# GpSimd clips the second result, and ScalarE adds its bias one step later

### What is the reference?

```python
def bconv3x3(x, w, stride=1):
    bx = binarize(x)
    bw = binarize(w)
    return jax.lax.conv_general_dilated(bx, bw, window_strides=(stride, stride), padding=[(1, 1), (1, 1)], ...)

x_act, x_idle = (x[:, :P], x[:, P:])
out = bn(bconv3x3(x_act, w1), ...)
out = hardtanh(out + x_act)
x_idle = x_idle + move0_bias[None, :, None, None]
out = channel_shuffle(jnp.concatenate([out, x_idle], axis=1))
x_act2, x_idle2 = (out[:, :P], out[:, P:])
out = bn(bconv3x3(x_act2, w2), ...)
out = hardtanh(out + x_act2)
x_idle2 = x_idle2 + move1_bias[None, :, None, None]
out = channel_shuffle(jnp.concatenate([out, x_idle2], axis=1))
```

### What was edited?

On VectorE, the whole-tile clip of the second result goes for images 0 to 29. GpSimd does it in two halves, the lower one after the lower sum and the upper one after the upper sum, and starts image n's only when VectorE has finished the first sum of image n+3, the last operation of a step. ScalarE adds the bias of that image one step later (image c-4 in step c), and its store goes out one step later too. In the queue of loads, the load of `pass` comes ahead of that of the main tile. The last two images keep their clips on VectorE, with a semaphore of their own.

```diff
--- before.py
+++ after.py
@@ -180,6 +180,8 @@
         low_summed = [sem(f"low_summed{k}") for k in (1, 2)]
         up_summed = [sem(f"up_summed{k}") for k in (1, 2)]
         clipped = [sem(f"clipped{k}") for k in (1, 2)]
+        clipped_low = sem("clipped_low")
+        clipped_half = sem("clipped_half")
         moved = sem("moved")
         lower_signs = sem("lower_signs")
         pass_added = sem("pass_added")
@@ -241,6 +243,8 @@
                 leaving = image(it, c - 1)
                 if leaving is not None:
                     load_mix(it, c - 1)
+                if image(it, c + 1) is not None and not (peeled and c + 1 < PASS_SLOTS // 2):
+                    load_pass(it, c + 1, reused=not peeled or c + 1 >= PASS_SLOTS)
                 ahead = c + AHEAD_AT_START - 1 if peeled and c < MAIN_SLOTS - AHEAD else c + AHEAD
                 if image(it, ahead) is not None and not (peeled and c == 0) and not (peeled and c < MAIN_SLOTS - AHEAD and ahead >= MAIN_SLOTS):
                     if peeled and ahead == MAIN_SLOTS - 1:
@@ -248,8 +252,6 @@
                         sp.wait_ge(s_signs[0], 1)
                         sp.wait_ge(s_signs[1], 1)
                     load_act(it, ahead, reused=not peeled or ahead >= MAIN_SLOTS)
-                if image(it, c + 1) is not None and not (peeled and c + 1 < PASS_SLOTS // 2):
-                    load_pass(it, c + 1, reused=not peeled or c + 1 >= PASS_SLOTS)
 
             for s in range(HIGH_SLOTS):
                 sp.wait_ge(high_out[s], 16 * (IMAGES // HIGH_SLOTS))
@@ -317,12 +319,12 @@
                 nc.vector.scalar_tensor_tensor(out=x_up, in0=bank_view(buffers(k, n)[0]), scalar=gain[:, k:k + 1], in1=x_up,
                                                op0=ALU.mult, op1=ALU.add).then_inc(up_summed[k], 1)
 
-            def clip(k, part, *sums):
+            def clip(k, part, *sums, signal=None):
                 for summed, n in sums:
 
                     dve.wait_ge(summed[k], n + 1)
                 nc.vector.tensor_scalar(part, part, high[:, k:k + 1], low[:, k:k + 1],
-                                        ALU.min, ALU.max).then_inc(clipped[k], 1)
+                                        ALU.min, ALU.max).then_inc(signal or clipped[k], 1)
 
 
             for k in (0, 1):
@@ -402,17 +404,15 @@
                     if in_halves(last):
 
                         sum_low(1, tile, last)
-                        clip(1, rows(tile, HROWS, HROWS), (low_summed, last))
+                        clip(1, rows(tile, HROWS, HROWS), (low_summed, last), signal=clipped_half)
                         sum_up(1, tile, last)
-                        clip(1, rows(tile, 0, HROWS), (up_summed, last))
+                        clip(1, rows(tile, 0, HROWS), (up_summed, last), signal=clipped_half)
                         continue
 
                     sum_up(1, tile, last)
                     sum_low(1, tile, last)
                 if ahead is not None:
                     scale_lower(ahead)
-                if last is not None:
-                    clip(1, tile[:, :], (low_summed, last), (up_summed, last))
                 if ahead is not None:
                     pack(0, ahead)
                 if now is not None:
@@ -557,27 +557,36 @@
                     act_engine.wait_ge(pass_in[slot], turn * 16 + 16)
                     nc.scalar.activation(pass_tile[slot][:, :], pass_tile[slot][:, :], ACT.Identity,
                                          bias=pass_add).then_inc(pass_added, 1)
-                if last is not None:
+                done = image(it, c - 4)
+                if done is not None and not in_halves(done):
+                    act_engine.wait_ge(clipped_low, done + 1)
+                    act_engine.wait_ge(clipped[1], done + 1)
+                    tile = main[main_slot(it, c - 4)[0]]
+                    nc.scalar.activation(tile[:, :], tile[:, :], ACT.Identity,
+                                         bias=clip_bias[:, 1:2]).then_inc(out_final, 1)
+                if in_halves(last):
+                    if last == IMAGES - 2:
+
+                        act_engine.wait_ge(out_final, ended(done))
+                        store_out(done, main_slot(it, c - 4)[0], 0, SIDE)
                     tile = main[main_slot(it, c - 3)[0]]
-                    parts = (rows(tile, HROWS, HROWS), rows(tile, 0, HROWS)) if in_halves(last) else (tile[:, :],)
-                    for part, done in enumerate(parts):
+                    for part, half in enumerate((rows(tile, HROWS, HROWS), rows(tile, 0, HROWS))):
                         if part == 1 and is_last(before):
 
                             round_low(1, before, reused=True)
-                        act_engine.wait_ge(clipped[1], ended(last, part))
-                        nc.scalar.activation(done, done, ACT.Identity,
+                        act_engine.wait_ge(clipped_half, ended(last, part) - (IMAGES - 2))
+                        nc.scalar.activation(half, half, ACT.Identity,
                                              bias=clip_bias[:, 1:2]).then_inc(out_final, 1)
-                        if in_halves(last):
-                            act_engine.wait_ge(out_final, ended(last, part))
-                            store_out(last, main_slot(it, c - 3)[0], (1 - part) * HROWS, HROWS)
+                        act_engine.wait_ge(out_final, ended(last, part))
+                        store_out(last, main_slot(it, c - 3)[0], (1 - part) * HROWS, HROWS)
                 if before is not None and not is_last(before):
                     round_low(1, before, reused=last is not None)
                 if leaving is not None:
                     act_engine.wait_ge(pass_added, leaving + 1)
                     store_pass(leaving, pass_slot(it, c - 1)[0])
-                if last is not None and not in_halves(last):
-                    act_engine.wait_ge(out_final, ended(last))
-                    store_out(last, main_slot(it, c - 3)[0], 0, SIDE)
+                if done is not None and not in_halves(done) and not in_halves(last):
+                    act_engine.wait_ge(out_final, ended(done))
+                    store_out(done, main_slot(it, c - 4)[0], 0, SIDE)
 
         @block.gpsimd
         def _(pool):
@@ -593,6 +602,19 @@
                 half = lanes[:, a * HALF:(a + 1) * HALF]
                 nc.gpsimd.affine_select(out=half, in_=half, compare_op=ALU.not_equal, fill=1.0,
                                         base=-a, pattern=[[-2, HALF]], channel_multiplier=1).then_inc(s_lanes, 1)
+
+            def clip_half(part, summed, n):
+                pool.wait_ge(summed[1], n + 1)
+                return nc.gpsimd.tensor_scalar(part, part, high[:, 1:2], low[:, 1:2], ALU.min, ALU.max)
+
+            pool.wait_ge(s_params, 1)
+            for n in range(IMAGES - 2):
+                tile = main[n % MAIN_SLOTS]
+                if n + 3 < IMAGES:
+
+                    pool.wait_ge(low_summed[0], n + 4)
+                clip_half(rows(tile, HROWS, HROWS), low_summed, n).then_inc(clipped_low, 1)
+                clip_half(rows(tile, 0, HROWS), up_summed, n).then_inc(clipped[1], 1)
 
 
 def kernel(x, L0_conv_w1, L0_conv_w2, L0_conv_bn1_gamma, L0_conv_bn1_beta, L0_conv_bn1_mean, L0_conv_bn1_var,
```

### What did one profiled run look like?

One profiled execution on the slowest core, in us unless ns is written; L12 is line 12 of the kernel. 1 busy time (PEld: TensorE's weight loads), 2 busy tenths in 40 slices (PEclk: granted clock), 3 DMA queues, 4 the chain that ended last, 5 costly groups with the idle time before them and its releaser, 6 DMA issues. The chain is left out here.

```text
span 529.5 us, 6991 instructions
## 1 busy us (share of the span) xinstructions
PE 457.8 (86%) x2616; PEld 253.9 (48%) x2616; DVE 495.2 (94%) x390; ACT 423.9 (80%) x227; POOL 1.3 (0%) x9
## 2 busy tenths in 40 slices
PE   4997988898888888988888899888888988888680
PEld 2454544455545454545444555454544554444340
DVE  5657999999999999999999999999999999999974
ACT  2564989888888898888889988888898888886644
POOL 0000000000000000000000000000000000000000
PEclk9899999999999999999999999999999999999886
DMA  8999888999999999999999999999999999988774
GB/s 308 430 370 340 326 328 315 409 419 421 416 424 432 420 427 413 424 427 413 423 427 426 427 404 413 429 421 415 427 427 424 423 407 433 423 315 315 279 322 182
DMA packets 24424, 206.81 MB, mean 391 GB/s; under 512 B 3296, under 2 KB 3296, under 8 KB 12512
## 3 DMA queue, kind: packets, MB, share of 16 engines
q1 hardware_dynamic: 12352, 103.95, 49.7%
q10 hardware_dynamic: 12064, 102.77, 45.9%
HBM read 103.95 MB, written 102.76 MB: 390 GB/s over the span
## 5 line engine op out<-in xcount | busy, mean ns | idle before, releaser
L433 PE MATMUL conv<-packed,signs 128*128 128x392 f16 x2304 | 413.7, 335 | 54.3 <-DVE main L317 41.9
L433 PEld LDWEIGHTS conv<-packed,signs 128*128 128x128 f16 x2304 | 223.6, 98 | 234.0 <-issue 66.2
L568 ACT ACTIVATE main<-main,t 128x3136 f32<-128x3136 f32 (+1 forms) x34 | 93.7, 2755 | 60.1 <-DVE main L324 60.1
L317 DVE SCALAR_TENSOR_TENSOR main<-conv,t,main 128x1568 f32<-128x1568 f32 x64 | 118.1, 1846 | 7.0 <-PE conv L443 7.0
L324 DVE TENSOR_SCALAR main<-main,t 128x3136 f32<-128x3136 f32 (+1 forms) x66 | 122.7, 1859 | 0.3
L309 DVE SCALAR_TENSOR_TENSOR main<-low_conv,t,main 128x1568 f32<-128x1568 f16 x64 | 118.0, 1843 | 1.9 <-ACT low_conv L503 1.9
L503 ACT ACTIVATE low_conv<-conv 128x1568 f16<-128x1568 f32 x64 | 93.8, 1466 | 16.6 <-PE conv L433 12.4
L549 ACT ACTIVATE high<-main,t 128x3136 f32<-128x3136 f32 x32 | 92.7, 2897 | 12.3 <-DVE main L324 12.3
L302 DVE TENSOR_TENSOR packed<-upper,lower 128x1680 f16<-128x1680 f16 x64 | 66.0, 1031 | 8.1 <-PE conv L433 4.5
L513 ACT ACTIVATE upper<-main,t 128x1624 f16<-128x1624 f32 x31 | 51.1, 1648 | 7.4 <-DMA main<-x 5.4
L443 PE MATMUL conv<-low_conv,unpack 128*128 128x392 f16 x256 | 52.8, 328 | 3.7 <-ACT low_conv L503 3.7
(11 more groups left out here) (39 smaller groups left out, 9.7 us busy)
## 6 DMA issues: line engine op xcount, KB each, us to landing
main<-x SPq DMA_DIRECT2D x31, 1568.0 KB, 12.5
out<-main ACTq DMA_DIRECT2D x30, 1568.0 KB, 12.2
pass<-x SPq DMA_DIRECT2D x32, 784.0 KB, 15.3
main<-x SPq DMA_DIRECT2D x32, 784.0 KB, 8.0
out<-high ACTq DMA_DIRECT2D x32, 784.0 KB, 9.3
out<-pass ACTq DMA_DIRECT2D x32, 784.0 KB, 8.2
out<-main ACTq DMA_DIRECT2D x4, 784.0 KB, 3.3
main<-w SPq DMA_DIRECT2D x2, 576.0 KB, 8.4
```

Source lines behind the costliest of these rows:

```text
L317: nc.vector.scalar_tensor_tensor(out=x_up, in0=bank_view(buffers(k, n)[0]), scalar=gain[:, k:k + 1], in1=x_up, op0=ALU.mult, op1=ALU.add). ...
L433: ins = nc.tensor.matmul(conv[b][:, chunk * BANK:chunk * BANK + CHUNK], signs[k][:, tap * P:(tap + 1) * P], window[:, :, 0:SIDE], start=(t ...
L568: nc.scalar.activation(done, done, ACT.Identity, bias=clip_bias[:, 1:2]).then_inc(out_final, 1)
```

### How long did it take before?

| | before |
|---|---|
| time, median of 3 executions | 531.12 us (531.12 to 534.17) |
| profiled execution, its own time | 531.57 us |
| its span | 529.5 us |
| VectorE busy | 495.2 us (94%) |
| TensorE busy | 457.8 us (86%) |
| ScalarE busy | 423.9 us (80%) |
| GpSimd busy | 1.3 us (0%) |
| HBM read, written | 103.95 MB, 102.76 MB: 390 GB/s over the span |

### Did it help?

The edit cost 9.7% of the run time.

| | before | after |
|---|---|---|
| time, median | 531.13 us | 583.27 us (581.11 to 586.73) |
| profiled execution, its own time | 531.57 us | 581.11 us |
| its span | 529.5 us | 579.3 us |
| VectorE busy | 495.2 us (94%) | 517.3 us (89%) |
| TensorE busy | 457.8 us (86%) | 468.8 us (81%) |

The changed kernel is slower, by a ratio of 1.097 (95% interval 1.090 to 1.105). That is 52 us, or 1.74 us for each of the 30 images whose second clip moved. VectorE has 30 instructions fewer (360 instead of 390), and yet it is busy 22 us longer.

A forecast was written before the change was run, and what follows sets the result against it. The prediction took VectorE as the bound, busy 59.59 of 60 us. 15.0 - 1.9 + 3.0 = 16.1 us per image adds 33 us over 30 images, 564 us; it forecast 556 us, range 522 to 610.

The forecast's parts named there:

- VectorE's fast operations: On VectorE, takes, first clip and two-SBUF-input sum, just when GpSimd's first half is released: expected held up by GpSimd's accesses.
- GpSimd's own cost: On GpSimd, second clip in halves: at 0.84 ns per element, at least 1.4 to 1.5 us each, two halves 3.0 us.
- VectorE's loss: On VectorE beside GpSimd's two half clips: it waits out all 3.0 us per image.
- 15.0 - 1.9 + 3.0 = 16.1 us: VectorE's time per image: 15.0 us before, less the removed 1.9 us clip, plus 3.0 us waiting for GpSimd; 564 us.
- The credit of 1.9 us: One whole-tile clip leaves VectorE: alone at most 1.9 us for each of 30 images, down to 13.1 us per image.
- the case that half of the clips is hidden under the sum out of PSUM: On VectorE, half of GpSimd's time is hidden under the PSUM sum: near 531 us.
- Transfers as a floor: DMA engines, busy share 1.01 at 422 GB/s, hold an image near 15 us, so little of the 1.9 us arrives.
- The later store: The store goes out one step later, shortening the transfers' lead: can only cost, no size given.

### Why was the prediction right and wrong?

**The main cause, foreseen.** The changed kernel is slower because GpSimd's clips hold up VectorE while they run. Two operations of VectorE pay for it: the lower take, which reads the signs of the lower half image out of the float32 tile, takes 2.29 instead of 1.06 us, and the pack behind it, which adds the signs of both halves out of SBUF, 2.31 instead of 1.03 us. The prediction said that GpSimd would hold up VectorE's fast operations and that the kernel would get slower. The runs show this cause outright: with GpSimd clipping an unread tile beside the unchanged kernel, the time rose from 530.85 to 583.8 us, as with the change (583.3 us); with GpSimd's clips cut to one column it fell to 532.4 us; with the full clips started beside the sums out of PSUM it was 536.0 us.

The Trainium skill ("SBUF — State Buffer", section "Who interferes with whom") says that a VectorE instruction in a two-port mode, or with two SBUF inputs, and a GpSimd instruction that reads SBUF exclude each other, and that one with a single SBUF input outside those modes doesn't contend. The traces agree: the float32 take and the two-input pack were stretched, the sum out of PSUM kept its 1,847 ns.

**Which operations are hit, right in part.** The prediction named the takes of both halves, the first clip (that of the first convolution's result, which stays on VectorE) and the sum with two SBUF inputs. The lower take was hit in nearly every step; the upper take and the first clip were longer by 0.14 and 0.15 us on average, and the sum with two SBUF inputs kept its 1,840 ns, as no GpSimd clip ran beside it in the steps read here. The pack, which the prediction did not name, carried nearly half of the loss.

**GpSimd's own cost, nearly right.** From two small rows, 0.84 ns per element, the prediction took at least 1.4 to 1.5 us for a half tile. Undisturbed it took 1.65 us. The two rows have 64 and 128 elements and differ in type too (float32 and bfloat16), so that they come this close is partly luck. VectorE's loss was put at 3.0 us per image; in the timeline it was 2.52 us (1.24 and 1.28), less than the 3.3 us of GpSimd's two clips.

**The step that failed: "15.0 - 1.9 + 3.0 = 16.1 us".** The credit of 1.9 us for the removed clip was taken whole, and the waits that VectorE meets once the clip is gone were put at nothing. The clean step before was 15.20 us; the changed one is 16.53 us at best, 1.33 us more, and 17.8 to 18.3 us in about every third step. Per image, from the mean lengths, counts and idle times between 100 and 400 us:

| VectorE, us per image | |
|---|---|
| clip taken away | -1.83 |
| lower take, packs, first clip and upper take longer | +1.10 + 1.10 + 0.15 + 0.14 = +2.49 |
| waits for TensorE ahead of the sum | +0.76 |
| waits ahead of pack and upper take | +0.24 |
| sum | +1.66 |

The sum answers to the 1.74 us per image of the measured times. Of the 1.83 us of credit, 1.00 us was turned into waits at once, mostly for TensorE. In the kernel before, the clip stood ahead of the pack and of the next sum out of PSUM (L324, L302 and L317 of that kernel; L443 are the last four of the twenty matmuls for which that sum waits):

```profile
305.16 1.91 DVE L324 TENSOR_SCALAR main<-main,t 128x3136 f32<-128x3136 f32 x1
...
305.89 0.82 PE L443 MATMUL conv<-low_conv,unpack 128*128 128x392 f16 x4
...
306.99 1.03 DVE L302 TENSOR_TENSOR packed<-upper,lower 128x1680 f16<-128x1680 f16 x1
...
307.93 1.85 DVE L317 SCALAR_TENSOR_TENSOR main<-conv,t,main 128x1568 f32<-128x1568 f32 x1
```

The matmuls ended at 306.71 and the sum began at 307.93, so at most 1.2 us of the clip's 1.83 could be won there, even with GpSimd costing nothing. That could have been read in the timeline before the change.

**A cost that the prediction lacked: TensorE's clock.** VectorE is late with the sum that frees TensorE's buffer, and so TensorE now stands still for some 2.8 us per image (1.4 before). In some steps its granted clock is lower after that. The timeline of the changed kernel in such a step (L319 is its sum out of PSUM; idle time and its releaser in brackets):

```profile
295.48 4.26 PE L433 MATMUL conv<-packed,signs 128*128 128x392 f16 x16 [2.76 <-DVE main L319]
...
299.58 0.82 PE L443 MATMUL conv<-low_conv,unpack 128*128 128x392 f16 x4
...
300.44 1.85 DVE L319 SCALAR_TENSOR_TENSOR main<-conv,t,main 128x1568 f32<-128x1568 f32 x1 [1.73 <-PE conv L443]
```

Sixteen matmuls behind an idle time of 2.76 us took 4.26 us. One step later the same sixteen, at 313.36 and behind 2.74 us, took 2.91 us. The windows view of both stretches gives the granted clock (PEclk):

```profile
core 0: us, PE busy (x) PEld busy (x) DVE busy (x) ACT busy (x) POOL busy (x), PEclk, DMA share, GB/s
295.00:299.50 4.50, 4.02 (x16) 1.99 (x17) 3.62 (x4) 4.06 (x2) 0.00 (x0) 0.63 0.94 286
313.00:317.00 4.00, 3.64 (x22) 2.14 (x23) 3.53 (x5) 3.97 (x2) 0.00 (x0) 1.00 0.82 226
```

It is 0.63 on average in the first, a mixture of the 1.2 and 2.4 GHz levels, and 1.00 in the second. VectorE then waits 1.73 us for its sum instead of 0.24 us. Six of 18 such groups between 100 and 400 us were slow, none of 20 in the kernel before, and the six steps that hold them are the ones of 17.8 to 18.3 us. With about 1.4 us each, this is about 0.5 us per image of the TensorE waits in the table. No run kept TensorE busy to take the clock out alone, so this share is read from the traces. With GpSimd clipping an unread tile beside the unchanged kernel, 8 of 18 such groups were slow, but VectorE still had its second clip to do meanwhile and waited only 1.0 us in 300 for TensorE. Whether the slow groups cost something there by another way was not separated: the seven steps in which both the lower take and the pack were stretched all came behind one.

**The forecast was set below its own sum.** 16.1 us per image gave 564 us, and the prediction went to 556 us; it also named 531 us, for the case that half of the clips is hidden under the sum out of PSUM, and that case did not come. With the release as written, both of GpSimd's clips collided in every step between 100 and 400 us. The range of 522 to 610 us holds the 583.3 us, but the rise is twice the forecast one (52 us, forecast 25 us).

**Transfers as a floor: right, but not what bounds the changed kernel.** The prediction held that little of the gain could arrive because the DMA engines showed a share of 1.01 at 422 GB/s. In the changed kernel they were at 380 GB/s and VectorE waited only 2.3 us in 300 us for loads, so they were not the cause of the slowdown. Where nothing collided the floor did show: with one-column clips the kernel stayed at 532.4 us, at the share of 1.01, and VectorE waited 23.7 us in 20 images for one load. That load stands in a ring: it is issued when ScalarE has moved the lower channels out of the clipped tile, the upper take of the next step waits for it, and the next first clip comes behind that take. It took 8.84 of the 15.60 us from one first clip to the next. With 1.2 of 6.4 MB per image left out besides, the kernel took 517.7 us. How much of the floor is the time of this one load and how much the total of the bytes was not separated, nor what the changed order of loads and stores adds to it.

**The later store, nearly free.** The prediction said it could only cost. With bias, store and load order changed alone and all clips on VectorE, the kernel took 534.9 us, 4 us more.

### What carries over to other kernels?

Before work moves to GpSimd, go through what VectorE does in that moment. Beside float32 takes in the fast form and operations with two SBUF inputs, 3.3 us of GpSimd's clips took 1.7 to 2.5 us of VectorE's time; beside a sum out of PSUM they took none. Then take the removed operation out of the timeline and look which wait ends next. Here TensorE's matmuls allowed at most 1.2 of 1.83 us, and the transfers, with one load in a ring, left nothing of it, so even clips placed where they cost VectorE nothing gave no gain.

### What was not expected of the hardware?

- GpSimd does not get its turn when it is released. With GpSimd clipping an unread tile beside the unchanged kernel, it was released at 269.75 us, and three back-to-back VectorE operations (upper take, first clip, lower take) ran at full speed before the pack was stretched; in other steps it came in one operation earlier. The same work thus cost VectorE 1.73 us per image there and 2.49 us in the changed kernel.
- Where VectorE stood idle at that moment, GpSimd came first. In one step of the changed kernel GpSimd began at 337.21 us, while VectorE waited 0.20 us for a load; its first clip took 1.64 us, and now the upper take (2.40 instead of 1.06 us) and the first clip (3.23 instead of 1.91 us) were stretched, while the lower take and the pack kept their lengths.
- A GpSimd clip of 128x1568 float32 has a length of 1.65 us undisturbed and a mean of 3.09 us in the changed kernel, where it collides. In the step at 304.15 us the two have 4.05 and 2.39 us. The length in the profile includes the waiting and is no measure of the work.
- TensorE's clock fell in one step and not in the next behind nearly the same idle time (2.76 and 2.74 us). With the clips started beside the sums out of PSUM it fell in three steps, behind 3.00, 2.06 and 2.06 us.
